# Turning the row maxima in the bank where they were formed

### Which function is being tuned?

```python
scores = jnp.einsum('bnqhd,bnkhd->bnhqk', qp, kp) * scale
attn = jax.nn.softmax(scores, axis=-1)
out = jnp.einsum('bnhqk,bnkhd->bnqhd', attn, vp).reshape(B, L, D)
return out @ out_w.T + out_b
```

### What was edited?

The turned maxima are written to bank 0 (`mx[0]`) and no longer to bank 7, and read from there. Bank 0 is also where the products for the maxima with an even number go. The wait of the turning for `x_att` is gone; the wait for `nm_ready` (the copy into `neg_maxT` is done) moves from the turning back to ahead of the first product for the maxima of a tile.

```diff
                     if lo == 0:
                         stacked(pe, s["k_in"], i // TC)
                         stacked(pe, s["q_in"], i // TC)
+                        pe.wait_ge(s["nm_ready"], i)
                     for m in range(lo, hi):
...
                 def turn_maxima(i, u):
                     pe.wait_ge(s["max_read"], (i + 1) * NM)
-                    after(pe, s["x_att"], i - 2)
-                    tr(misc[0:H, 0:P], neg_max[u][:], ident).then_inc(s["nmt_mm"], 1)
+                    tr(mx[0][0:H, 0:P], neg_max[u][:], ident).then_inc(s["nmt_mm"], 1)
...
                 def turn_back(i):
                     pe.wait_ge(s["raw_ready"], i + 1)
                     after(pe, s["x_att"], i)
-                    pe.wait_ge(s["nm_ready"], least(i + 3, T))
                     for g in range(4):
...
-                pe.wait_ge(s["nm_ready"], 1)
                 maxima(1, 0, NM)
...
                 def keep_maxima(i):
                     dve.wait_ge(s["nmt_mm"], i + 1)
                     after(dve, s["shift_in"], i * 2 * 16)
-                    v.tensor_scalar(neg_maxT[:], misc[0:H, 0:P], 1 / SHIFT, None, ALU.mult).then_inc(s["nm_ready"], 1)
+                    v.tensor_scalar(neg_maxT[:], mx[0][0:H, 0:P], 1 / SHIFT, None, ALU.mult).then_inc(s["nm_ready"], 1)
```

### What does the profiler show before the change?

The page is one execution under the profiler, slowest core; times in us unless marked ns, Lnnn a source line. Parts: engine busy times, 40 slices in busy tenths (PEclk is TensorE's granted clock), DMA queues, the critical chain, the costliest instruction groups (busy, mean ns, idle before and its releaser), DMA issues.

```text
span 1006.9 us, 23220 instructions
## 1 busy us (share of the span) xinstructions
PE 797.2 (79%) x8478; PEld 597.6 (59%) x8479; DVE 608.0 (60%) x1397; ACT 381.0 (38%) x750; POOL 244.4 (24%) x216
## 2 busy tenths in 40 slices
PE   5976998887897777777786999966105999999992
PEld 3543565654566666665452666645105999989992
DVE  3543786567734555555866888847775565656561
ACT  3423555343321222222332566555134444344340
POOL 1230001100003665564110000001002444544441
PEclk9985997798997999999996999995556999999997
DMA  8995001243223222223996000029262333333434
GB/s 252 104 170 116 3 3 64 85 125 98 95 90 127 83 74 78 78 78 101 186 117 76 3 3 3 3 85 393 112 209 84 67 73 69 70 72 67 75 59 110
DMA packets 70733, 94.66 MB, mean 94 GB/s; under 512 B 14320, under 2 KB 56432, under 8 KB 70640
## 3 DMA queue, kind: packets, MB, share of 16 engines
q1 hardware_dynamic: 53264, 56.66, 24.5%
q0 software_dynamic: 15424, 34.75, 13.5%
q10 hardware_dynamic: 1984, 2.39, 0.7%
HBM read 63.09 MB, written 19.92 MB: 82 GB/s over the span
## 4 chain that ended last, share of the span: by engine, by line
PE 53%; DVE 19%; DMA 8%; issue 7%; another core or an unknown queue 5%; ACT 4%; SPq 1%; DVEq 1%; ACTq 0%; POOLq 0%; POOL 0%
PE bank L844 12%; PE bank L857 10%; PE bank L636 4%; PE bank L657 3%; DVE arena L1565 3%; PE bank L762 3%; PE bank L605 3%; PE bank L491 3%; DMA arena<-neg_maxT 2%; DVE neg_max L1288 2%; PE bank L713 2%; PE bank L506 2%; PE bank L623 2%; DVE arena L1600 2%
## 5 line engine op out<-in xcount | busy, mean ns | idle before, releaser
L844 PE MATMUL bank<-arena 128*128 128x128 f16 x3024 | 307.5, 222 | 4.2 <-DVE arena L1570 3.3
L857 PE MATMUL bank<-arena 128*128 x1224 | 281.5, 273 | 6.2 <-DVE arena L1578 2.9
L844 PEld LDWEIGHTS bank<-arena 128*128 x3024 | 267.2, 99 | 21.1 <-issue 4.6
L1730 POOL DMA_INDIRECT arena<-xn_d,get_i x87 | 88.8, 1020 | 208.8 <-DVE arena L1565 160.3
L1156 ACT ACTIVATE arena<-bank,arena 128x128 f32<-128x128 f32 x312 | 86.2, 379 | 124.5 <-DMA arena<-in_exp_b 61.3
L1288 DVE TENSOR_REDUCE neg_max<-bank 128x2 f32<-128x512 f32 (+1 forms) x180 | 117.0, 685 | 25.6 <-PE bank L605 24.9
L857 PEld LDWEIGHTS bank<-arena 128*128 128x128 f16 x1224 | 119.5, 98 | 19.2 <-issue 17.4
L1022 ACT ACTIVATE arena<-bank 128x1024 f32<-128x1024 f32 x96 | 96.5, 1026 | 20.8 <-PE bank L623 20.6
L1740 POOL DMA_INDIRECT sum_d<-arena,put_i x39 | 64.1, 1644 | 111.2 <-DVE arena L1591 93.2
L829 PE MATMUL bank<-consts,arena 128*128 128x128 f32 x174 | 35.8, 291 | 68.3 <-DVE arena L1565 34.7
L1578 DVE TENSOR_TENSOR arena<-arena 128x512 f16<-128x512 f32 (+1 forms) x126 | 74.4, 591 | 4.3
(11 more groups left out here) (190 smaller groups left out, 1113.6 us busy)
## 6 DMA issues: line engine op xcount, KB each, us to landing
arena<-arena SPq DMA_DIRECT2D x96, 128.0 KB, 6.8
arena<-in_exp_up SPq DMA_DIRECT2D x11, 512.0 KB, 3.7
arena<-in_exp_up SPq DMA_DIRECT2D x5, 1024.0 KB, 13.6
arena<-in_exp_dn SPq DMA_DIRECT2D x5, 1024.0 KB, 16.6
arena<-in_exp_b SPq DMA_DIRECT2D x39, 128.0 KB
arena<-in_ctxT SPq DMA_DIRECT2D x8, 512.0 KB, 10.0
xn_d<-arena POOLq DMA_DIRECT2D x8, 512.0 KB, 6.1
arena<-ranked_d SPq DMA_DIRECT2D x8, 512.0 KB, 8.7
```

Of the source, the lines that this page charges most:

```text
L844: last = mm(upP[u][:, m // (UB // 2), m % (UB // 2) * P:(m % (UB // 2) + 1) * P], weights(e, 0, w, k * UPW[l] + m * P, P), rowsT[u][x][:, ...
L857: last = mm(yP[u], hidT[u][x][:, k], weights(e, 1, w, k * D, D), start=n == 0, stop=n == n_second - 1)
L1730: pool.indirect_dma_start(rows[i % 2], None, xn_d[l], bass.IndirectOffsetOnAxis(ap=get_i[:, i:i + 1], axis=0)).then_inc(s["rows_in"][i % 2 ...
```

### What were the times without the change?

| what | value |
|---|---|
| median of 3 runs | 1005.24 us (1000.8 to 1007.97) |
| the profiled execution | 1008.69 us, span 1006.9 us |
| PE busy | 797.2 us (79%) |
| DVE busy | 608.0 us (60%) |
| ACT busy | 381.0 us (38%) |
| L1288, the reductions of the maxima | 117.0 us, 180 of them, 685 ns each |
| L605, the products for the maxima | 62.0 us, 480 of them |
| L1294, the copy into neg_maxT | 30 of them, 271 to 280 ns |
| L612, the turning of the maxima | 30 of them |

### What did the forecast say?

TensorE and VectorE, waiting for each other several times per attention step, were taken to set the pace, not ACT or DMAs. 1005.2 + 5.3 (layer 1) + 2.4 (layer 0) = about 1013 us; likeliest 1012, range 1005 to 1017 us.

### What happened to the run time?

Slower: a run takes 1.2% more time than it did.

The changed kernel is slower: 1017.14 us (median of 10 runs, 1014.28 to 1022.06) against 1006.77 us (10 runs, 1000.8 to 1010.92), a ratio of 1.0116 with a 95% interval of 1.0086 to 1.0147. That is 11.7 us more (0.0116 x 1006.77), between 8.7 and 14.8; the two medians are 10.4 us apart. The profiled execution took 1014.13 us, its span is 1012.3 us. One of the 17 runs of the kernel before that the experiments are compared with was slow, 3853.95 us, and is left out of the ratios.

What follows compares the result with a forecast made beforehand.

Steps and rivals of the forecast that it cites:

- 0.41 us in each layer 1 step: Layer 1 attention: first maxima product starts about 578.81, 0.41 us later; all taken for about 13 steps, +5.3 us.
- 0.25 us in each layer 0 step: Layer 0 attention: product comes at about 125.70, 0.25 us later; 0.2 us taken for 12 steps, +2.4 us.
- The main cause: Attention steps: the next tile's first maxima product must wait until neg_maxT has been read out of bank 0.
- the signal from VectorE's copy to TensorE: Attention steps, both layers: after the 0.28 us read of bank 0, signalling takes some 0.15 us before the product starts.
- slack might absorb it: Attention steps: part of the 0.4 us can vanish in slack, so 1012 us is likeliest, not about 1013 us.
- VectorE's idle time of 0.63 us later in the layer 1 step: Layer 1 step, strongest opposing case: 0.6 us idle absorbs the shift while layer 0 keeps its earlier turning; 1003 us.
- The early turning: Layer 0 step: turning the maxima no longer waits for the addition to x_res, so starts 0.15 us earlier.
- The sum: Whole kernel: 1005.2 us before, plus 5.3 us for layer 1 and 2.4 us for layer 0, about 1013 us.

### Why the prediction missed

What was argued: TensorE would have to stand between turning the maxima and the first product of the next tile, 0.41 us in each layer 1 step and 0.25 us in each layer 0 step; 7.7 us by the sum on top of 1005.2 us, 1012 us as the likeliest, at most 1017 us. Measured: 1017.14 us, 11.7 us more than before (8.7 to 14.8).

- **The main cause was named rightly.** The changed kernel is slower because TensorE must now wait, ahead of the first product for the maxima of a tile, until VectorE has copied the turned maxima out of bank 0. TensorE idles 0.34 to 0.35 us for it in the steps shown (9.7 us in 25 waits), and VectorE starts its reductions 0.5 us later. With that wait alone added to the old kernel, the turned maxima left in bank 7, the layer 1 step took the changed kernel's 8.04 us (7.55 before). With the wait ahead of the second product instead, and the maxima turned into bank 1, the step took 7.57 us and the kernel 1003.51 us, a ratio of 0.9973 to the kernel before.
- **The step that failed first: the signal from VectorE's copy to TensorE, taken as 0.15 us.** That figure came from the wait for the addition in a layer 0 step (end 124.86, next product 125.01). Behind the copy it is 0.25 us: the copy ends at 577.49 + 0.28 = 577.77 and the product starts at 578.02, in layer 0 at 125.24 and 125.49. The trace before had a nearer pair for it, a product for the maxima that waits for a reduction: its loads start 0.20 us after the end of the reduction (610.94 + 1.88 = 612.82, 613.02). The delay in a layer 1 step was therefore 0.95 - 0.44 = 0.51 us and not 0.41, and the step grew by 0.49 us; 13 steps of it are 6.4 us where 5.3 were counted. From its first to its last turning layer 1 took 6.3 us more.
- **The step that failed second: a little of the sum was taken off, as slack might absorb it.** In layer 1 next to none was absorbed, 0.49 of 0.51 us came through. VectorE's idle time of 0.63 us later in the layer 1 step was seen in the profile, and it was 0.63 us again after the change. It is no slack: it is the round trip in which TensorE waits for VectorE's reduction and VectorE then waits for the product, so a delay ahead of it passes through. The rows, first before, with the signals from a reduction to TensorE, then changed:

```profile
577.19 0.68 DVE L1288 TENSOR_REDUCE neg_max<-bank 128x2 f32<-128x512 f32 x1
...
577.96 0.09 PEld L612 LDWEIGHTS bank<-consts,neg_max 128*16 128x16 f32 x1 [0.21 <-DVE neg_max L1288]
...
610.94 1.88 DVE L1288 TENSOR_REDUCE neg_max<-bank 128x2 f32<-128x512 f32 x3
...
613.02 0.12 PEld L605 LDWEIGHTS bank<-arena 48*128 48x128 f16 x4 [0.21 <-DVE neg_max L1288]
...
613.45 1.29 DVE L1288 TENSOR_REDUCE neg_max<-bank 128x2 f32<-128x512 f32 x2 [0.63 <-PE bank L605]
```

```profile
580.36 1.88 DVE L1286 TENSOR_REDUCE neg_max<-bank 128x2 f32<-128x512 f32 x3
...
582.43 0.12 PEld L606 LDWEIGHTS bank<-arena 48*128 48x128 f16 x4 [0.21 <-DVE neg_max L1286]
...
582.87 1.29 DVE L1286 TENSOR_REDUCE neg_max<-bank 128x2 f32<-128x512 f32 x2 [0.63 <-PE bank L606]
```

- **Layer 0 came out near the forecast, in part by luck.** 0.2 us in 12 steps was taken, 2.4 us; the step grew by 0.24 us (5.43 to 5.67), but in ten steps. The early turning was counted at 0.15 us and gave 0.23: with the wait for the addition put back the step took 5.90 us. The larger gain and the slower signal nearly cancelled. The whole of layer 0's attention grew by only 1.8 us, since its last step was shorter in that trace (8.18 against 8.83 us), at a granted clock of about 0.71 from 160 to 166 us where it was about 0.51 before.
- **The sum started too low.** It stood on 1005.24 us, the median of three runs; the median of ten was 1006.77. That is 1.5 of the 5.1 us between 1012 and 1017.14. Another 0.9 us is what was taken off for slack, and 0.4 us the attention (8.1 us in the traces against 7.7).
- **What is left is open, and the granted clock does not account for it.** Between the attention's 8.1 us and the 11.7 us of the ratio are some 3 us (2.3 us by the medians), and 8.1 lies just under the lower bound of 8.7. The granted clock, averaged over the run, was 0.903 in the changed kernel's profiled execution, the highest of its 12 runs, and 0.898 in that of the kernel before. In the runs it goes with the time: the changed kernel took 1016.01 us at 0.902 and 1020.6 us at 0.892. The median clocks of the two kernels are about the same (0.898 and 0.896). A straight line through 16 runs of the kernel before falls by 6.4 us for each 0.01 of clock. By this estimate the changed kernel lies 12.0 us above the line on average, where its steps account for 8.8 (ten of 0.24 and thirteen of 0.49 us). The kernel with the change in layer 1 only lies 5.6 us above it, where its steps account for 6.5; the old kernel with the wait alone 12.4 and the changed kernel with the wait for the addition put back 12.0, where steps account for some 11 (ten of 0.45 and thirteen of 0.49 us). So a rest of some 3 us stands in the changed kernel alone, and no run here shows where it lies. The upper end of the range, 1017 us, left no room for it.

The change had to move the wait: bank 0 now holds what VectorE reads while TensorE wants to write the next product there. The Trainium skill's PSUM — Partial Sum Buffer, section "PSUM bank collisions raise a hardware error", says that such accesses have to be kept apart by semaphores per bank and quadrant of partitions, not per address, since disjoint columns of one bank collide too. No run here tried it without the wait. So the price of putting the turned maxima there is set by who uses the bank next: in bank 7 that was the turning back, which came after the product, and TensorE stood for the copy in two steps only, 2.3 us in all.

### What carries over to other kernels?

When a small result is moved to another bank, ask which instruction writes that bank next, and whether the engine that must read the result can be done by then. Two rotating banks are not equal: the one that is needed first has no time to give (8.04 us a step), the one that is needed second has that of a whole reduction (7.57 us a step).

Idle time of the engine behind is slack only if it ends with something that doesn't itself depend on the delayed work; here two engines that waited for each other in turn passed a delay of 0.51 us on as 0.49 us. The latency of a signal is read from the pair of operations that will wait for each other where the trace has one, and bounded by the nearest pairs where it has not: from VectorE to TensorE these traces have 0.09 us (the last reduction to the turning, 577.19 + 0.68 = 577.87 to 577.96) to 0.25 us (the copy to the product).

Times of single runs are compared at the same granted clock: 0.01 of it was worth 6.4 us here, about half of what the change cost.

### What did the runs show that was not expected?

How long TensorE's clock stays low at the start of layer 1's attention differed between the profiled executions. Each kernel was profiled once, so whether the kernel has a part in it is not shown. Two stretches of the view by windows, the kernel before and the kernel with the wait alone (from, to, length; busy us of PE, PEld, DVE, ACT and POOL with their counts; granted clock; DMA share; GB/s):

```profile
550.00:552.00 2.00, 2.00 (x31) 1.44 (x34) 1.38 (x2) 1.79 (x2) 0.00 (x0) 0.50 0.04 8
552.00:554.00 2.00, 1.22 (x25) 0.55 (x14) 0.80 (x2) 0.00 (x0) 0.00 (x0) 0.84 0.00 0
554.00:556.00 2.00, 2.00 (x46) 1.41 (x47) 1.41 (x3) 0.55 (x2) 0.00 (x0) 1.00 0.00 0
```

```profile
566.00:568.00 2.00, 2.00 (x36) 1.41 (x36) 0.69 (x1) 1.22 (x2) 0.00 (x0) 0.50 0.03 8
568.00:570.00 2.00, 2.00 (x20) 1.00 (x12) 0.83 (x2) 0.00 (x0) 0.00 (x0) 0.69 0.00 0
570.00:572.00 2.00, 2.00 (x45) 1.22 (x43) 1.41 (x4) 0.29 (x1) 0.00 (x0) 1.00 0.00 0
```

TensorE is granted 0.50, its 1.2 GHz level, at the start of this attention, and full clock comes some 7 us after the loop's first turning in the one (545.71 to about 553) and some 20 us after it in the other (549.42 to about 569); in the last stretch at 0.50 TensorE was busy for all of its 2 us in both. With the wait alone the steps that fell into it took 10.9 and 11.2 us, where the kernel before had 9.6 and 7.6 and full-clock steps take 8.04: some 4 us of this execution's time (10.9 - 9.6 - 0.5 and 11.2 - 8.04, the wait's own 0.5 us a step taken off). That is a third of the 12.4 us that the wait costs by the ratio, so effects of a few us are read from steps at full clock. The changed kernel and the one with the change in layer 1 only started as the kernel before did (steps of 9.6 and 8.0 us, 9.9 and 8.0 us). The fastest kernel, with the wait ahead of the second product, had a long stretch: its first steps took 10.9 and 12.6 us, and from the first to the last turning its layer 1 took 114.4 us, as much as the changed kernel's 114.1, though its full-clock steps are 0.47 us shorter. With the wait for the addition put back, one step far into layer 1 took 9.59 us, and the clock was 0.50 in its middle:

```profile
630.00:632.00 2.00, 1.71 (x26) 1.15 (x24) 1.88 (x5) 1.26 (x3) 0.00 (x0) 0.95 0.01 2
632.00:634.00 2.00, 2.00 (x28) 1.26 (x27) 1.51 (x3) 1.90 (x3) 0.00 (x0) 0.50 0.00 0
634.00:636.00 2.00, 2.00 (x31) 1.22 (x23) 0.46 (x1) 0.00 (x0) 0.00 (x0) 0.70 0.03 8
```
